# A graph layer with a recurrent last part: the gates' input products move into the first round of the recurrence, and o's products move ahead of the identity products

## The chip, the core and the metric

The kernel runs on one core of a Trainium2 chip. The metric is the device time of one execution in microseconds (us). Before the change it is 1476.96 us, the median of three runs (1476.86 to 1479.36).

## What is computed

The layer takes 2500 nodes of width 256 and a list of edges. It normalizes the nodes, adds a three-layer edge convolution and a linear attention to them, and then runs a recurrence over the nodes as one sequence. Only that last part is touched by the change. With `x` the normalized rows (`xt` in time order), it is:

```python
xi, xg, xo = xt @ U_i + b_i, xt @ U_c + b_c, xt @ U_o + b_o
def step(carry, xs):
    h, c = carry
    i_t = sigmoid(xi_t + h @ V_i)
    g_t = tanh(xg_t + h @ V_c)
    o_t = sigmoid(xo_t + h @ V_o)
    c_new = h * c + i_t * g_t
    h_new = o_t * tanh(c_new)
    return (h_new, c_new), h_new
```

The forget gate is computed by the reference and not used. The result of the layer is the nodes plus `h` of every step.

## The kernel before, in words

The sequence is padded to 2560 rows and cut into 32 chunks of 80 rows (`CH`, `L`). All 32 chunks are stepped at once, so one step works on 32 columns for each half of the width. A round is one pass over the 80 steps. Round 0 starts at step 8 (`SKIP`) from zero states, so it has 72 steps. Rounds 1 to 3 have 80 steps each and start every chunk from the end of the chunk before it in the round before; after round 3 a flag decides whether more rounds are needed, and in the runs shown none are. Round 0 is `full=False`, the others are `full=True`. In a full round only the difference of the new and the old `h` is multiplied in the step itself, and the products with the old `h` (`preload_old`, 24 matmuls, L1408) are laid into the banks one step ahead.

Ahead of the recurrence stands the gate stage. For each of 20 row tiles VectorE normalizes (L1024), TensorE transposes (L1371) and ScalarE copies to `hT` (L581). Then, for eight spans of 320 rows, six blocks `b` (two halves of the gates i, c, o) are multiplied by `U` in f32 (L1383), ScalarE adds the bias and stores the sum in fp16 (L589), and VectorE stores what fp16 left over (L1032). `gate_input_order` interleaves transposes and spans. The sums lie in `xg` as [part, block, chunk, step], so the 64 values of one step stand 162 bytes apart. Copies of step 0 are kept in slot `L` (L1056). A few memsets on VectorE (L1037 to L1045), the split of `V` into two fp16 parts (L1047, L1050) and a warm-up Sigmoid on ScalarE (L595) stand in the same stage.

In a step TensorE waits for the new `h` (`new_done`), and then issues in this order: four products for gate c (`add(2)`, `add(3)`), four for i, the six identity products that lay the gates' sums of the next step into its banks (`preload`, L1398), a wait for `h_kept`, four products for o (L1422), and in a full round the 24 of `preload_old`. ScalarE takes tanh of c (L603), sigmoid of i (L605), sigmoid of o (L608) and tanh of the cell (L611), in that order. VectorE forms h times c (L1074), the new cell by a scan (L1079), in a full round `old_h` (L1085), then the new `h` (L1088 in a full round, L1093 in round 0; this is `new_done`), its f32 copy (L1095) and the kept row (L1098, which is `h_kept`). Every engine runs its own list in its own order, joined by semaphores; there is no planner.

Of the kernel before, what the change touches and what calls it, by code (L numbers as in the profile page):

```python
# [5 lines left out]
FP16 = mybir.dt.float16  # L6
# [8 lines left out]
def graph_layer_kernel(nc, x, src, dst, W0, b0, W1, b1, W2, b2, Wf, bf, Wqkv, Wout, gamma,  # L15
# [61 lines left out]
    TC = 4  # L77
# [7 lines left out]
    with ctx:  # L85
# [117 lines left out]
        o1 = (L + 1) * 3 * GW  # L203
        xg = at32[:, 0:o1].bitcast(FP16).rearrange("p (q b c t) -> p q b c t", q=2, b=3 * KH, c=CH)
# [54 lines left out]
        u_loaded v_loaded gb_loaded g_done g_stored g_rest g_wrap ident_done v_hi v_lo st_init  # L259
# [64 lines left out]
        TW = TC * L  # L324

        def gate_columns(s, b, q):

            return xg[:, q, b, TC * s:TC * s + TC, 0:L]

        def gate_input_order(transpose, gates):  # L330

            t = 0
            for s in range(-1, NP // TW):
                while t < min(NT, -(-(s + 2) * TW // P)):
                    transpose(t)
                    t += 1
                if s >= 0:
                    gates(s)
# [156 lines left out]

        @block.scalar
        def _(act):
# [81 lines left out]
            def copy_transposed(t):  # L579
# [4 lines left out]
            def store_gates(s):  # L584

                for b in range(3 * KH):
                    n = s * 3 * KH + b
                    act.wait_ge(S["g_done"], n + 1)
                    nc.scalar.activation(gate_columns(s, b, 0), ps[n % 4][:, 0:TW].rearrange("p (c t) -> p c t", c=TC),  # L589
                                         ACT.Identity, bias=gcol[:, b // KH, b % KH:b % KH + 1]) \  # L590
                        .then_inc(S["g_stored"], 1)

            gate_input_order(copy_transposed, store_gates)
            act.wait_ge(S["warm_done"], 1)
            nc.scalar.activation(warm[:, 0:1], warm[:, 1:2], ACT.Sigmoid)  # L595


            def steps(r, first, end, full):
                with act.Fori(first // UN, end // UN) as j:
                    n = r * L + j * UN - SKIP  # L600
                    for u in range(UN):
                        act.wait_ge(S["cg_done"], n + (u + 1))
                        nc.scalar.activation(factors[:, :, 1], ps[2 + u % 2][:, 0:GW], ACT.Tanh)  # L603
                        act.wait_ge(S["ci_done"], n + (u + 1))
                        nc.scalar.activation(terms[:, :, 0], ps[u % 2][:, 0:GW], ACT.Sigmoid) \  # L605
                            .then_inc(S["gi_done"], 1)
                        act.wait_ge(S["co_done"], n + (u + 1))
                        nc.scalar.activation(go, ps[4 + u % 2][:, 0:GW].rearrange("p (k c) -> p k c", k=KH),  # L608
                                             ACT.Sigmoid)
                        act.wait_ge(S["c_done"], n + (u + 1))  # L610
                        nc.scalar.activation(tc, cell[:, (u + 1) % 2].rearrange("p (k c) -> p k c", k=KH), ACT.Tanh,  # L611
                                             scale=-1.0).then_inc(S["tc_done"], 1)
# [5 lines left out]
        def _(dve):  # L618
# [408 lines left out]
            def gate_rests(s):  # L1027

                for b in range(3 * KH):
                    n = s * 3 * KH + b  # L1030
                    dve.wait_ge(S["g_stored"], n + 1)
                    nc.vector.scalar_tensor_tensor(  # L1032
                        out=gate_columns(s, b, 1), in0=ps[n % 4][:, 0:TW].rearrange("p (c t) -> p c t", c=TC),
                        scalar=gcol[:, b // KH, b % KH:b % KH + 1], in1=gate_columns(s, b, 0),
                        op0=ALU.add, op1=ALU.subtract).then_inc(S["g_rest"], 1)
                if s == 3:
                    nc.vector.memset(warm[:, :], 0.0).then_inc(S["warm_done"], 1)  # L1037
                    nc.vector.memset(st[:, 15 * GW:o2 + S2], 0.0).then_inc(S["st_init"], 1)
                    nc.vector.memset(cell0, 0.0).then_inc(S["st_init"], 1)
                    nc.vector.memset(h0, 0.0).then_inc(S["st_init"], 1)  # L1040
                    nc.vector.memset(rows_h[:, :, 0:SKIP + 1, :], 0.0).then_inc(S["st_init"], 1)
                if s == 4:
                    nc.vector.memset(before[:, :, :, SKIP], 0.0).then_inc(S["st_init"], 1)
                    nc.vector.memset(rows_h[:, :, L, 0:1], 0.0).then_inc(S["st_init"], 1)
                    nc.vector.memset(hist[:, :, 0:1], 0.0).then_inc(S["st_init"], 1)  # L1045
                    dve.wait_ge(S["v_loaded"], 48)
                    nc.vector.tensor_scalar(Vhi, Vraw, -1.0, None, ALU.mult).then_inc(S["v_hi"], 1)  # L1047
                if s == 5:
# [3 lines left out]

# [12 lines left out]
            def steps(r, first, end, full):  # L1065
                with dve.Fori(first // UN, end // UN) as j:
                    n = r * L + j * UN - SKIP
                    for u in range(UN):
# [27 lines left out]
                        if full:  # L1096
                            dve.wait_ge(S["preloaded"], m + (u + 1))
# [397 lines left out]
```

## Time and profile before

| What | Value |
|---|---|
| Runs, median of three | 1476.96 us |
| Profiled execution, whole | 1477.87 us |
| Its span, first to last instruction | 1476.2 us |
| TensorE busy | 1222.8 us (83%) |
| VectorE busy | 835.7 us (57%) |
| ScalarE busy | 413.9 us (28%) |
| Mean granted TensorE clock | 0.728 of full speed |

The page gives the busy time of each engine over the span, a strip of 40 slices with the granted clock, the costliest groups of instructions, and the chain of work that ended last. In the strip, TensorE's clock stands at 9 tenths or more in most slices up to the recurrence and at 5 tenths in all slices of it. The busy time of TensorE counts a matmul from its issue to the modelled end of its last row, so matmuls overlap and a busy engine is not a full one. The timeline shows single instructions with their starts; there the order on each engine and the waits between them can be followed.

### The profile page before, as it was taken

What the parts mean: (1) busy time and instruction counts of PE and PEld (TensorE: products, weight loads), DVE (VectorE), ACT (ScalarE), POOL (GpSimd) and SP (SyncE); (2) the same over time, 40 slices, a digit from 0 to 9 for tenths busy, and PEclk for the clock granted to TensorE, in tenths of its full rate; (3) what the DMA queues carried; (4) which work ended last, traced back from release to release, by engine and by line L of the source; (5) the groups of instructions that cost most, each with busy time, mean ns of one, the idle gap of its engine ahead of it and who ended that gap; (6) DMA issues with size and microseconds to landing.
All of it is one profiled execution on the core that took longest, in us unless ns stands there. A gap on an engine that the chain in (4) does not pass through costs nothing.

```text
span 1476.2 us, 39820 instructions
## 1 busy us (share of the span) xinstructions
PE 1222.8 (83%) x14447; PEld 852.2 (58%) x14447; DVE 835.7 (57%) x2691; ACT 413.9 (28%) x1661; POOL 23.9 (2%) x40
## 2 busy tenths in 40 slices
PE   4878886799999999998776666888888888888886
PEld 2445545544444444445555555777777777777774
DVE  5577799844333232127455555666666666666665
ACT  2233337500110011001443333333333333333331
POOL 1031000000000000000000000000000000000000
PEclk9988985599999999999995555555555555555556
DMA  6000000000000000001000000000000000000002
GB/s 185 1 1 0 1 15 1 1 0 1 7 8 0 0 0 0 0 0 43 1 0 1 0 0 0 2 0 0 0 2 2 0 0 0 2 1 0 0 0 72
DMA packets 14754, 12.97 MB, mean 9 GB/s; under 512 B 2168, under 2 KB 14428, under 8 KB 14684
## 3 DMA queue, kind: packets, MB, share of 16 engines
q1 hardware_dynamic: 14684, 11.99, 2.7%
q8 instruction: 49, 0.80, 0.2%
q14 instruction: 21, 0.17, 0.0%
HBM read 9.43 MB, written 2.56 MB: 8 GB/s over the span
## 4 chain that ended last, share of the span: by engine, by line
PE 63%; DVE 21%; ACT 8%; issue 6%; DVEq 0%; DMA 0%; ACTq 0%
PE bank L1339 17%; PE bank L1398 15%; PE bank L1422 11%; PE bank L1154 8%; DVE Yp L1088 7%; ACT Yp L611 5%; DVE rz L915 5%; PE bank L1383 4%; PE bank L1359 3%; PE bank L1239 1%; DVE Yp L1093 1%; ACT Yp L608 1%; DVE AT L806 1%; PE bank L1185 1%; DVE X L882 1%
## 5 line engine op out<-in xcount | busy, mean ns | idle before, releaser
L1422 PE MATMUL bank<-Yp,rz 128*128 128x32 f16 x3744 | 214.9, 191 | 141.8 <-DVE Yp L1088 88.3
L1422 PEld LDWEIGHTS bank<-Yp,rz 128*128 128x128 f16 x3744 | 185.5, 109 | 174.6 <-DVE Yp L1088 113.5
L1398 PE MATMUL bank<-AT,ident_h 128*128 (+1 forms) x1878 | 279.2, 299 | 2.2 <-DVE AT L1056 2.2
L1339 PE MATMUL bank<-AT,Yp 128*128 (+2 forms) x1200 | 258.6, 377 | 2.4 <-DVE Yp L874 2.4
L1339 PEld LDWEIGHTS bank<-AT,Yp 128*128 (+1 forms) x1200 | 117.5, 98 | 144.8 <-issue 11.3
L1398 PEld LDWEIGHTS bank<-AT,ident_h 128*128 128x128 f16 x1878 | 176.9, 107 | 26.4 <-DVE AT L1056 2.7
L1408 PE MATMUL bank<-Yp,Wd 128*128 (+1 forms) x2880 | 186.0, 188 | 0.0
L1408 PE MATMUL bank<-Yp,rz 128*128 (+1 forms) x2880 | 185.9, 188 | 0.0
L1079 DVE TENSOR_TENSOR_SCAN Yp<-Yp 128x128 f32<-128x128 f32 x312 | 132.6, 425 | 88.3 <-ACT Yp L605 87.1
L1088 DVE TENSOR_TENSOR_SCAN Yp<-Yp 128x132 f16<-128x132 f32 x240 | 103.9, 433 | 127.5 <-ACT Yp L611 127.5
L1408 PEld LDWEIGHTS bank<-Yp,Wd 128*128 128x128 f16 x2880 | 165.7, 103 | 0.0
L1408 PEld LDWEIGHTS bank<-Yp,rz 128*128 128x128 f16 x2880 | 165.7, 103 | 0.0
L603 ACT ACTIVATE Yp<-bank 128x64 f32<-128x64 f32 x312 | 71.7, 230 | 267.5 <-PE bank L1422 267.5
L1154 PE MATMUL bank<-Wcat,hT 128*128 128x512 f32 (+1 forms) x320 | 124.9, 546 | 3.9 <-DVE X L882 3.9
L994 DVE SCALAR_TENSOR_TENSOR tmp<-bank,scale,rz 128x512 f32<-128x512 f32 (+1 forms) x30 | 20.9, 738 | 188.8 <-PE bank L1339 188.8
L608 ACT ACTIVATE Yp<-bank 128x64 f32<-128x64 f32 x312 | 71.6, 230 | 188.4 <-PE bank L1422 188.4
L571 ACT ACTIVATE hT<-tmp 128x512 f32<-128x512 f32 (+1 forms) x30 | 18.7, 624 | 301.8 <-DVE tmp L1005 301.3
L1154 PEld LDWEIGHTS bank<-Wcat,hT 128*128 128x128 f32 x320 | 56.8, 189 | 71.2 <-issue 38.5
L1074 DVE SCALAR_TENSOR_TENSOR Yp<-AT,Yp 128x64 f32<-128x64 f32 x312 | 82.5, 264 | 6.1 <-issue 3.4
L611 ACT ACTIVATE Yp<-Yp 128x64 f32<-128x64 f32 x312 | 79.3, 254 | 1.3 <-DVE Yp L1079 1.3
L1095 DVE TENSOR_TENSOR AT<-Yp 128x64 f32 x312 | 77.8, 249 | 0.3 <-issue 0.3
L1300 PE MATMUL bank<-rz 128*128 128x80 f16 x630 | 48.3, 267 | 27.5 <-DVE rz L915 27.5
(196 smaller groups left out, 1282.2 us busy)
## 6 DMA issues: line engine op xcount, KB each, us to landing
out<-X SPq DMA_DIRECT2D x4, 512.0 KB
X<-in_x SPq DMA_DIRECT2D x3, 640.0 KB, 6.0
Wcat<-in_L_gnn_Wf SPq DMA_DIRECT2D x4, 256.0 KB, 4.2
AT<-in_L_mix_Wqkv SPq DMA_DIRECT2D x1, 768.0 KB, 8.5
Wcat<-in_L_gnn_W SPq DMA_DIRECT2D x3, 256.0 KB, 5.1
Wd<-in_L_gnn_W SPq DMA_DIRECT2D x3, 256.0 KB, 5.7
AT<-in_src SPq DMA_DIRECT2D x1, 640.0 KB
AT<-in_dst SPq DMA_DIRECT2D x1, 640.0 KB
```

Source lines behind the costliest of these rows:

```text
L608: nc.scalar.activation(go, ps[4 + u % 2][:, 0:GW].rearrange("p (k c) -> p k c", k=KH), ACT.Sigmoid)
L611: nc.scalar.activation(tc, cell[:, (u + 1) % 2].rearrange("p (k c) -> p k c", k=KH), ACT.Tanh, scale=-1.0).then_inc(S["tc_done"], 1)
L915: nc.vector.tensor_tensor(hot[:, n % 2].rearrange("p g (n o) -> p g n o", o=2), halves(iota[:, :], w // 2), pair[:, g_, :].unsqueeze(2).to ...
L1074: nc.vector.scalar_tensor_tensor(out=kc(terms[:, :, 1]), in0=h_in, scalar=-1.0, in1=kc(cell[:, now]), op0=ALU.mult, op1=ALU.mult) \
L1079: nc.vector.tensor_tensor_scan(pairs[:, new].rearrange("p n o -> p (n o)"), factors.rearrange("p n o -> p (n o)"), terms.rearrange("p n o ...
L1088: nc.vector.tensor_tensor_scan(news[:, new], factors_h.rearrange("p n o -> p (n o)"), terms_h.rearrange("p n o -> p (n o)"), 0.0, ALU.mult ...
L1095: nc.vector.tensor_tensor(h_out, go, tc, ALU.mult).then_inc(S["h_f32"], 1)
L1154: ins = nc.tensor.matmul(bank[:, off:off + w.shape[2]], hT[:, k, col(t)], w[:, k, :], start=(k == 0), stop=(k == KH - 1))
L1339: ins = nc.tensor.matmul(ps[base + k][:, 0:w], lhs, rhs, start=start and part == 0, stop=stop and part == 1)
L1398: nc.tensor.matmul(ps[2 * g + u % 2][:, 0:GW].rearrange("p (b c) -> p b c", b=KH), ident_h[:, :], part, start=q == 0, stop=False, skip_gro ...
L1408: ins = nc.tensor.matmul(bank[:, o:o + CH], w[:, k, col(b)], rows_h[:, k, ds(row, 1), first:first + CH] .rearrange("p t c -> p (t c)"), st ...
L1422: ins = nc.tensor.matmul(bank[:, o:o + CH], Vhi[:, k, col(b)], chunks(new_h[u % 2], 1, shift)[:, k], start=False, stop=k == KH - 1, skip_g ...
```

## The change

The gate stage keeps the 20 transposes, which now run in one go, and the six blocks of one span only: the eight steps 8 to 15. The blocks of the other steps are computed in round 0: in each iteration of eight steps, steps `u` = 0 to 5 carry one block for the next eight steps each (in the last iteration, for steps 0 to 7). A block is now two f32 matmuls of 256 columns, which read `hT` in runs of eight values, one run for each chunk, and go to banks 6 and 7 in turn. ScalarE stores the block of step `u` at the end of that step; VectorE stores the rest in step `u` + 1, behind the scan of the cell. `xg` is now [part, step, block, chunk], so that the 64 values of a step lie side by side, and slot `L` and its copies are gone. Seven memsets go from VectorE to GpSimd, where they wait for the last aggregation. In every step o's four products stand ahead of the identity products; the wait for `h_kept` goes from TensorE to ScalarE, ahead of o's sigmoid, and in full rounds TensorE waits for it ahead of `preload_old`. On ScalarE and VectorE the last iteration of round 0 is written out beside the loop.

```diff
-        xg = at32[:, 0:o1].bitcast(FP16).rearrange("p (q b c t) -> p q b c t", q=2, b=3 * KH, c=CH)
+        xg = at32[:, 0:o1].bitcast(FP16).rearrange("p (q t b c) -> p q t b c", q=2, b=3 * KH, c=CH)
...
+        def gate_columns(first, b, q):
+            return xg[:, q, ds(first, UN), b, :]
+        def gate_sums(b):
+            return ps[6 + b % 2][:, 0:CH * UN].rearrange("p (c t) -> p t c", t=UN)
...
+            pool.wait_ge(S["agg_done"], LAYERS * NC)
+            nc.gpsimd.memset(st[:, 15 * GW:o2 + S2], 0.0).then_inc(S["st_init"], 1)
...
 @block.scalar
+            for t in range(NT):
                 act.wait_ge(S["xt2_done"], t + 1)
                 nc.scalar.copy(hT[:, :, col(t)], ps[4 + t % 2][:, 0:D].rearrange("p (k n) -> p k n", k=KH)) \
                     .then_inc(S["xt2_copied"], 1)
...
+            def store_gates(m, first, b):
+                act.wait_ge(S["g_done"], m + 1)
+                nc.scalar.activation(gate_columns(first, b, 0), gate_sums(b), ACT.Identity,
+                                     bias=gcol[:, b // KH, b % KH:b % KH + 1]).then_inc(S["g_stored"], 1)
+            for b in range(GB):
+                store_gates(b, SKIP, b)
...
+                act.wait_ge(S["co_done"], n + (u + 1))
+                act.wait_ge(S["h_kept"], n + (u + 1))
+                nc.scalar.activation(go, ps[4 + u % 2][:, 0:GW].rearrange("p (k c) -> p k c", k=KH), ACT.Sigmoid)
+                act.wait_ge(S["c_done"], n + (u + 1))
+                nc.scalar.activation(tc, cell[:, (u + 1) % 2].rearrange("p (k c) -> p k c", k=KH), ACT.Tanh,
+                                     scale=-1.0).then_inc(S["tc_done"], 1)
+                if gates_of is not None and u < GB:
+                    store_gates(j * GB + u, gates_of, u)
...
 @block.vector
+            for t in range(NT):
+                normalized(t)
+            nc.vector.memset(warm[:, :], 0.0).then_inc(S["warm_done"], 1)
+            dve.wait_ge(S["v_loaded"], 48)
+            nc.vector.tensor_scalar(Vhi, Vraw, -1.0, None, ALU.mult).then_inc(S["v_hi"], 1)
+            def gate_rests(m, first, b):
+                dve.wait_ge(S["g_stored"], m + 1)
+                nc.vector.scalar_tensor_tensor(out=gate_columns(first, b, 1), in0=gate_sums(b),
+                                               scalar=gcol[:, b // KH, b % KH:b % KH + 1],
+                                               in1=gate_columns(first, b, 0), op0=ALU.add, op1=ALU.subtract) \
+                    .then_inc(S["g_rest"], 1)
+            for b in range(GB):
+                gate_rests(b, SKIP, b)
+                if b == 1:
                     dve.wait_ge(S["v_hi"], 1)
                     nc.vector.scalar_tensor_tensor(out=Vlo, in0=Vraw, scalar=-1.0, in1=Vhi, op0=ALU.mult,
                                                    op1=ALU.subtract).then_inc(S["v_lo"], 1)
-            for q in range(2):
-                nc.vector.tensor_copy(xg[:, q, :, :, L], xg[:, q, :, :, 0]).then_inc(S["g_wrap"], 1)
...
+                                             0.0, ALU.mult, ALU.add).then_inc(S["c_done"], 1)
+                if gates_of is not None and 1 <= u <= GB:
+                    gate_rests(j * GB + (u - 1), gates_of, u - 1)
...
 @block.tensor
+            def gate_products(m, first, b):
+                if isinstance(m, int) and m < 2:
+                    pe.wait_ge(S["xt2_copied"], NT)
+                    pe.wait_ge(S["u_loaded"], 48)
+                else:
+                    pe.wait_ge(S["g_rest"], m - 1)
+                for k in range(KH):
+                    ins = nc.tensor.matmul(ps[6 + b % 2][:, 0:CH * UN].rearrange("p (c t) -> p c t", t=UN),
+                                           Ucat[:, k, col(b)],
+                                           hT[:, k, :].rearrange("p (c t) -> p c t", t=L)[:, :, ds(first, UN)],
+                                           start=(k == 0), stop=(k == KH - 1))
+                ins.then_inc(S["g_done"], 1)
+            for b in range(GB):
+                gate_products(b, SKIP, b)
+            pe.wait_ge(S["g_rest"], GB)
             pe.wait_ge(S["v_lo"], 1)
...
-                        part = xg[:, q, g * KH:(g + 1) * KH, :, ds(t, 1)].rearrange("p b c t -> p b (c t)")
+                        part = xg[:, q, ds(t, 1), g * KH:(g + 1) * KH, :].rearrange("p t b c -> p (t b c)")
...
                 add(0)
                 add(1).then_inc(S["ci_done"], 1)
-                preload(u + 1, t)
-                pe.wait_ge(S["h_kept"], n + (u + 1))
                 add(4)
                 add(5).then_inc(S["co_done"], 1)
+                if gates_of is not None and u == UN - 1:
+                    pe.wait_ge(S["g_rest"], j * GB + GB)
+                preload(u + 1, 0 if wrap else t)
+                if gates_of is not None and u < GB:
+                    gate_products(j * GB + u, gates_of, u)
                 if full:
+                    pe.wait_ge(S["h_kept"], n + (u + 1))
                     if wrap:
                         preload_old(u + 1, L, 0)
```

## Rows read from the trace of the kernel before

**Rows 1.** Busy time by stage: stretch, its length, busy by engine, clock, DMA.
```profile
694.45:773.08 78.63, 62.00 (x233) 41.44 (x233) 38.15 (x80) 34.10 (x70) 0.00 (x0) 0.96 0.04 14
773.79:916.34 142.55, 89.05 (x1298) 74.43 (x1296) 82.26 (x359) 52.26 (x288) 0.00 (x0) 0.51 0.00 0
916.34:1456.03 539.69, 451.05 (x10080) 409.19 (x10080) 340.75 (x1450) 173.15 (x960) 0.00 (x0) 0.50 0.00 1
```

**Rows 2.** The new h's instruction by line: count, ns min/median/max, first and last start.
```profile
L1093 DVE TENSOR_TENSOR Yp<-Yp x72: 233/236/240, 775.4 to 916.0; 128x64 f16<-128x64 f32 x72
...
L1088 DVE TENSOR_TENSOR_SCAN Yp<-Yp x240: 432/433/435, 918.6 to 1455.6; 128x132 f16<-128x132 f32 x120
```

**Rows 3.** Timeline of a step of a full round: start, us, engine, line.
```profile
1002.00 0.40 PE L1422 MATMUL bank<-Yp,rz 128*128 128x32 f16 x8 [0.36 <-DVE Yp L1088]
...
1002.23 0.89 PE L1398 MATMUL bank<-AT,ident_h 128*128 x6
...
1002.70 0.42 DVE L1079 TENSOR_TENSOR_SCAN Yp<-Yp 128x128 f32<-128x128 f32 x1 [0.30 <-ACT Yp L605]
...
1002.94 0.29 PE L1422 MATMUL bank<-Yp,rz 128*128 128x32 f16 x4
...
1003.26 0.23 ACT L608 ACTIVATE Yp<-bank 128x64 f32<-128x64 f32 x1 [0.60 <-PE bank L1422]
...
1003.38 0.26 ACT L611 ACTIVATE Yp<-Yp 128x64 f32<-128x64 f32 x1
...
1003.74 0.43 DVE L1088 TENSOR_TENSOR_SCAN Yp<-Yp 128x132 f16<-128x132 f32 x1 [0.53 <-ACT Yp L611]
...
1004.21 0.22 DVE L1098 TENSOR_TENSOR Yp<-Yp 128x64 f32 x1
...
1004.24 0.40 PE L1422 MATMUL bank<-Yp,rz 128*128 128x32 f16 x8 [0.37 <-DVE Yp L1088]
```

**Rows 4.** Timeline of the first step of round 1, VectorE and ScalarE.
```profile
917.76 0.42 DVE L1079 TENSOR_TENSOR_SCAN Yp<-Yp 128x128 f32<-128x128 f32 x1
...
918.22 0.26 ACT L611 ACTIVATE Yp<-Yp 128x64 f32<-128x64 f32 x1 [0.37 <-DVE Yp L1079]
```

**Rows 5.** Timeline of a step of round 0, VectorE and ScalarE.
```profile
778.45 0.42 DVE L1079 TENSOR_TENSOR_SCAN Yp<-Yp 128x128 f32<-128x128 f32 x1 [0.30 <-ACT Yp L605]
...
779.14 0.25 ACT L611 ACTIVATE Yp<-Yp 128x64 f32<-128x64 f32 x1
...
779.42 0.23 DVE L1093 TENSOR_TENSOR Yp<-Yp 128x64 f16<-128x64 f32 x1 [0.54 <-ACT Yp L611]
```

**Rows 6.** Timeline of the gate stage and the first products behind it.
```profile
694.45 1.12 PE L1371 MATMUL bank<-ident,Yp 128*128 128x128 f32 x4 [2.82 <-DVE Yp L1024]
...
736.99 6.63 PE L1383 MATMUL bank<-hT,Wcat 128*128 128x320 f32 x24
...
771.44 1.28 ACT L595 ACT_TABLE_LOAD   x1
...
773.08 0.89 PE L1398 MATMUL bank<-AT,ident_h 128*128 128x64 f16 x6 [2.23 <-DVE AT L1056]
...
773.79 0.38 PE L1422 MATMUL bank<-Yp,rz 128*128 128x32 f16 x8
```

**Rows 7.** Timeline of the last transposes at the kernel's end, VectorE.
```profile
1465.10 7.51 DVE L1132 TENSOR_TENSOR X<-X,bank 128x256 f32<-128x256 f32 x16 [0.35 <-PE bank L1469]
```

**Rows 8.** Single lines: count, ns min/median/max, first and last start, shapes.
```profile
L550 ACT ACTIVATE Yp<-bank,scale x60: 457/474/476, 176.5 to 567.0; 128x256 f16<-128x256 f32 x60
...
L874 DVE SCALAR_TENSOR_TENSOR Yp<-bank,scale,Yp x60: 476/484/485, 178.1 to 567.5; 128x256 f16<-128x256 f32 x60
...
L1050 DVE SCALAR_TENSOR_TENSOR Wd<-rz x1: 1751/1751/1751, 755.0 to 755.0; 128x1536 f16<-128x1536 f32 x1
```

**Rows 9.** Busy time and clock of two short stretches, columns as in rows 1.
```profile
700.00:703.00 3.00, 3.00 (x11) 2.09 (x10) 1.11 (x2) 1.31 (x3) 0.00 (x0) 0.86 0.00 0
...
775.00:778.00 3.00, 1.54 (x27) 1.20 (x28) 1.67 (x9) 1.09 (x6) 0.00 (x0) 0.65 0.02 5
```

More of the change, by code:

```diff
@@ L322, in rounds @@
             eng.nop()
[L324 to L338, printed above, removed]
+        GB = 3 * KH
+        def gate_columns(first, b, q):
+            return xg[:, q, ds(first, UN), b, :]
+        def gate_sums(b):
+            return ps[6 + b % 2][:, 0:CH * UN].rearrange("p (c t) -> p t c", t=UN)
         @block.sync
@@ L582, in copy_transposed @@
                     .then_inc(S["xt2_copied"], 1)
[L584 to L593, printed above, removed]
@@ new lines, in steps @@
+            def steps(r, first, end, full):
+                lo, hi = first // UN, end // UN
+                if not full:
+                    with act.Fori(lo, hi - 1) as j:
+                        for u in range(UN):
+                            body(r, j, u, j * UN + UN)
+                    for u in range(UN):
+                        body(r, hi - 1, u, 0)
+                    return
+                with act.Fori(lo, hi) as j:
+                    for u in range(UN):
+                        body(r, j, u)
@@ new lines, in steps @@
+            def steps(r, first, end, full):
+                lo, hi = first // UN, end // UN
+                if not full:
+                    with dve.Fori(lo, hi - 1) as j:
+                        for u in range(UN):
+                            body(r, j, u, False, j * UN + UN)
+                    for u in range(UN):
+                        body(r, hi - 1, u, False, 0)
+                    return
+                with dve.Fori(lo, hi) as j:
+                    for u in range(UN):
+                        body(r, j, u, True)
@@ L1412, in preload_old, with step @@
                 ins.then_inc(S["preloaded"], 1)
-            def step(r, j, u, full, shift=0, wrap=False):
+            def step(r, j, u, full, shift=0, wrap=False, gates_of=None):
                 n = r * L + j * UN - SKIP
@@ L1443, in steps @@
                 lo, hi = first // UN, end // UN
-                if full:
+                if not full:
+                    with pe.Fori(lo, hi - 1) as j:
+                        for u in range(UN):
+                            step(r, j, u, False, gates_of=j * UN + UN)
                     for u in range(UN):
-                        step(r, 0, u, True, shift=u == 0)
-                    lo, hi = 1, hi - 1
-                with pe.Fori(lo, hi) as j:
+                        step(r, hi - 1, u, False, wrap=u == UN - 1, gates_of=0)
+                    return
+                for u in range(UN):
+                    step(r, 0, u, True, shift=u == 0)
+                with pe.Fori(1, hi - 1) as j:
                     for u in range(UN):
-                        step(r, j, u, full)
-                if full:
-                    for u in range(UN):
-                        step(r, hi, u, True, wrap=u == UN - 1)
+                        step(r, j, u, True)
+                for u in range(UN):
+                    step(r, hi - 1, u, True, wrap=u == UN - 1)
             def after(r, look):
```

133 lines of the change are left out of this document (46 added, 87 removed).

## The prediction, made before the result was known

> **What bounds the kernel now.** I read the page's strip first: TensorE's clock is full nearly everywhere up to the recurrence and half in all of it. Then the busy time by stage [rows 1]. The gate stage takes 78.6 us, with TensorE busy for 62 of them at full clock. Round 0 takes 142.6 us and the three full rounds 539.7 us, both at clock 0.50 to 0.51, which is 1.2 of the 2.4 GHz. By the counts of the new h [rows 2] round 0 has 72 steps and the full rounds 240. A step is 142.55 / 72 = 1.98 us in round 0 and 539.69 / 240 = 2.25 us in a full round.
>
> What sets a step is seen in the timeline [rows 3]. I call S the start of c's products (1002.00). The 12 products with the new h need little time, but six identity products stand in between: they begin at S + 0.23, and o's four come at S + 0.94, 0.71 us later. So o's sigmoid starts at S + 1.26 (its row names o's products as what it waited for) and the cell's tanh right behind it at S + 1.38. The scan of the cell, which the tanh needs, had begun at S + 0.70 and ended at S + 1.12. Scan start to tanh start is 0.68 us here. Where the scan is the later one, in the first step of a full round [rows 4], it is 918.22 − 917.76 = 0.46 us. So o's path is late by 0.22 us in every full step. In round 0 the same distance is 779.14 − 778.45 = 0.69 us [rows 5], late by 0.23 us.
>
> **Part 1, o's products ahead.** Nothing is added; the order changes. C's and i's products and the two first activations stay where they are. O's products then start at S + 0.23 and are through TensorE before S + 0.6, so o's sigmoid can run behind i's and is done at about S + 0.8, ahead of the tanh at S + 0.70 + 0.46 = S + 1.16. The scan is what is late next, and the gain is the 0.22 to 0.23 us above. The new wait on ScalarE is for the kept row of the step before, which ends at 1004.21 + 0.22, that is 0.19 us behind the next S (1004.24) [rows 3]. Behind the wait stand o's sigmoid and the cell's tanh, and VectorE behind them, but it is over some 0.35 us before o's products are. TensorE has room: 12 products at about 0.03 us (eight in 0.23 us [rows 3]), at most 0.71 for the identity products and 24 x 0.03 for the old ones make 1.8 us in a step of 2.02 us. Three of the 240 steps open a round and already run by the scan [rows 4]: 237 x 0.23 = 54.5 us. From below: half of that if o's sigmoid still came late in some steps; from above: 57 us, or some 5 us more if the clock rose in the rounds.
>
> **Part 2, the identity products read side by side.** They take 118 ns each at half clock (0.71 / 6 [rows 3]) and the same at full clock (773.79 − 773.08 = 0.71 us for six [rows 6], in the stretch before the clock fell), so the read and not the array sets this. Side by side I bound one between 29 ns (a product of 32 values, above) and 118 ns and take 53, twice 27: 0.32 us for six. With part 1 this is off the path; it only makes room on TensorE.
>
> The Trainium skill (SBUF — State Buffer, Specifications (TRN2)) says that a 16-byte line wants at least two hits for full bandwidth. A stride of 162 bytes never hits a line twice, the new layout does, so the rule and the two rows agree on part 2; it would let the gate products' reads, in runs of eight f32, go at full rate. Against the change speaks another sentence (Advanced Engine Details and Errata, PSUM Cachelines): any access pattern that is not contiguous slows matmuls significantly. By the first the sum below stands; by the second it is the first rival.
>
> **Part 3, the gate stage.** It runs now from 694.45 to 773.08 us [rows 1, 6]. What stays is 20 transposes and six blocks. A transposed pair takes 1.12 us cold [rows 6], with the handover some 0.63 us a tile; warm, the nearest row is the transposes at the kernel's end, 7.51 / 16 = 0.47 us a tile [rows 7]. I take six cold and 14 warm: 10.4 us, and 0.7 us for the last copy, to 705.5. A block of 320 columns took (6.63 − 0.17) / 6 = 1.08 us at full clock [rows 6], so one of 256 takes 0.86 us. ScalarE's store is 0.47 us and VectorE's rest 0.48 us (256 columns from a bank to fp16 [rows 8]). Two banks make block b wait for the rest of b − 2. ScalarE first loads the Sigmoid table (1.28 us [rows 6]) and V's second part (1.75 us [rows 8]) stands between the rests of blocks 1 and 2. Laid out by hand: store 0 ends at 707.5, rest 1 at 708.5, V's part at 710.2, block 5 at 712.4, rest 5 at 713.6. The first identity product then starts at 713.6 instead of 773.08: 59.5 us gone. If all transposes run cold and so do the blocks, 53; with nothing cold, 61. The seven memsets now on GpSimd start once the last aggregation is over, ahead of this stage, and nothing waits for them for tens of us: no cost, and a few us if they lost that cover.
>
> **Part 4, the blocks inside round 0.** Of the 72 steps, 54 carry a block and 18 don't. Without a block a step is 1.98 − 0.23 = 1.75 us. With one, TensorE has 0.35 + 0.32 + 0.86 = 1.53 us at full clock and 0.35 + 0.32 + 1.73 = 2.40 us at half. At full clock the chain of the step is the longer one. The block is done at about S + 1.7; the store of 0.47 us begins there and reaches into the next step, whose tanh of c is due at S + 1.75 + 0.32: it comes some 0.05 us late, and all of ScalarE's step behind it. VectorE's rest of 0.48 us stands behind the scan, which ends at S + 1.12, and the new h is due at S + 0.70 + 779.42 − 778.45 − 0.23 = S + 1.44 [rows 5], so the rest can push it by up to 0.15 us. I take 1.85 us at full clock. At half clock TensorE itself is the bound, 2.40 us.
>
> The clock is the open size. It fell to half in 775 to 778 (mean 0.65 [rows 9]), after the blocks had ended (ScalarE, done with the last one, loads its table at 771.44 [rows 6]) and two thin steps had run; and it rose in 700 to 703 (mean 0.86 [rows 9]), in the first dense blocks behind the transposes from 694.45 on [rows 6]. Six steps with blocks are dense; the two without leave some 4 us of thin work (three steps less one block). Always full: 54 x 1.85 + 18 x 1.75 = 131.4 us. Falling in every iteration, with two blocks cold each time: 9 x (2 x 2.40 + 4 x 1.85 + 2 x 1.75) = 141.3. Always half: 161. I take 138: 4.5 us gone, between 11 gained and 18 lost.
>
> **Sum.** 59.5 + 4.5 + 54.5 = 118.5 us, so the span goes from 1476.2 to 1357.7. Outside the span lay 1477.87 − 1476.2 = 1.67 us: 1359.4 for the profiled execution, which stands 0.9 us above the median of the runs (1476.96). For the median I say 1358.
>
> **Rivals.**
> Blocks cold in all of round 0: each thin stretch lets the clock fall and the dense one is not enough to lift it. For it: all of the recurrence runs at half clock although TensorE counts as busy 84% of it in the full rounds [rows 1]. Against it: at 2.40 us TensorE would be busy without a gap for six steps, and every gapless stretch I saw ended at full clock. Time 1358 + 161 − 138 = 1381.
> The full rounds gain nothing, because o's sigmoid is held by something else, the wait for the kept row or ScalarE's own order. For it: the wait stands now on an engine of the path. Against it: its margin of 0.35 us. Time 1358 + 54.5 = 1412.
> Slower: the blocks' strided read of `hT` is the bound. If each value of a run cost what it costs the identity products, 118 / 64 = 1.85 ns, and f32 goes four times through the array (320 columns in 0.54 us is four times 320 at 2.4 GHz), a block is 2 x 256 x 4 x 1.85 ns = 3.8 us. A step with it is 4.5 us, round 0 272 us and the gate stage 17 us longer: 1358 + 134 + 17 = 1509. It decides from a block of about 3.2 us on. Against it: the products with h read every second fp16 value at 0.03 us [rows 3], so a short stride is free, and a run of eight is denser.
>
> **How the numbers follow.** The forecast 0.78, cold blocks 0.12, no gain in the full rounds 0.05, the slow read 0.05. The forecast's own cases reach from 1340 (all parts at their upper end, and a clock that rises) to 1376. With the cold case, 1338 to 1392 leaves out about 2 in 10. Repeats of the kernel differ by up to 0.2%, which is what I count as no change: faster 0.94, same 0.01, slower 0.05.
>
> **What would show it.** Part 1: in a full step the cell's tanh waits for the scan and starts 0.46 us behind its start; the step is 2.02 us; o's sigmoid starts before S + 0.7. Part 2: six identity products in about 0.32 us. Part 3: the first step at about 714 us. Part 4: steps 0 to 5 of an iteration at 1.85 us where the clock is full and 2.40 where it is half, round 0 between 131 and 142 us. The forecast is wrong if a block takes over 1.8 us, if ScalarE sits at o's sigmoid for the kept row, or if VectorE's rest holds the new h by more than 0.2 us.

## The result, and the profile after

The changed kernel takes 1375.58 us, the median of four runs (1372.24 to 1375.86); the kernel before, run beside it, 1478.16 us. The ratio is 0.930, with a 95% interval of 0.928 to 0.932. The forecast was 1358 us with a range of 1338 to 1392: the time lies in the range, 17.6 us above the number, and four of the terms are to be corrected.

The changed kernel's busy time by stage comes first. Columns as in [rows 1]; the stretches run from the first transpose to the first identity product (gate stage), from there to the first product with the old `h` (round 0), and from there to the last one (full rounds).

```profile
695.42:717.36 21.94, 18.86 (x65) 11.01 (x65) 12.77 (x28) 11.59 (x28) 0.00 (x0) 0.69 0.16 51
717.36:865.03 147.67, 127.72 (x1537) 98.60 (x1538) 99.76 (x417) 72.53 (x344) 0.00 (x0) 0.88 0.00 0
865.03:1351.10 486.07, 422.03 (x10066) 376.65 (x10063) 339.20 (x1445) 173.55 (x960) 0.00 (x0) 0.50 0.00 1
```

The kernel before, cut at the same three places, had 78.7, 144.3 and 538.1 us (that is [rows 1] with slightly different ends, cut to 0.1 us). So the gate stage gave 56.8 us, the full rounds 52.0, and round 0 took 3.4 back: 105.4 us. The span fell by 1476.2 − 1374.2 = 102.0. The stage began 1.0 us later in this execution, and what follows the last product took 23.1 instead of 20.7 us. No edit lies in either part, and both differ from execution to execution: over all executions below the first transpose starts between 688.6 and 695.6 us, and the end takes 20.7 to 23.5 (e8 aside, which runs a fourth full round). That is why the parts are compared by their lengths in the trace from here on.

A full round's step, from the timeline (start, duration, engine, line; what the engine waited for stands in brackets). L1439 are the products with the new `h`, L1416 the identity products, L1425 those with the old `h`, L601, L603, L606 and L608 tanh of c, the two sigmoids and tanh of the cell, L1078 the scan, L1089 the new `h`:

```profile
1001.02 0.50 PE L1439 MATMUL bank<-Yp,rz 128*128 128x32 f16 x12 [0.19 <-DVE Yp L1089]
1001.36 0.71 PE L1416 MATMUL bank<-AT,ident_h 128*128 x6
1001.57 0.23 ACT L606 ACTIVATE Yp<-bank 128x64 f32<-128x64 f32 x1
1001.72 0.42 DVE L1078 TENSOR_TENSOR_SCAN Yp<-Yp 128x128 f32<-128x128 f32 x1 [0.29 <-ACT Yp L603]
1001.98 0.20 PE L1425 MATMUL bank<-Yp,rz 128*128 x1
1002.18 0.26 ACT L608 ACTIVATE Yp<-Yp 128x64 f32<-128x64 f32 x1 [0.37 <-DVE Yp L1078]
1002.54 0.43 DVE L1089 TENSOR_TENSOR_SCAN Yp<-Yp 128x132 f16<-128x132 f32 x1 [0.31 <-ACT Yp L608]
```

All 12 products run together now. O's sigmoid starts 0.55 us after the step's first product, and the cell's tanh waits for the scan: 1002.18 − 1001.72 = 0.46 us from one start to the other, where [rows 3] had 0.68. ScalarE doesn't wait for the kept row: over all 312 steps o's sigmoid has no idle time ahead of it (busy us, mean ns, idle us before it):

```profile
L606 ACT ACTIVATE Yp<-bank 128x64 f32<-128x64 f32 x312 | 73.3, 235 | 0.0
```

But the identity products still take 1001.98 − 1001.36 = 0.62 us from their first start to the next instruction's; 0.32 was forecast.

Two steps of round 0 with a block each, at full clock. L1398 are the block's products (x4, since each of its two f32 matmuls stands as two records), L591 is ScalarE's store of a block, L1094 the new `h`:

```profile
753.89 0.67 PE L1416 MATMUL bank<-AT,ident_h 128*128 x6
...
754.47 1.13 PE L1398 MATMUL bank<-hT,Wcat 128*128 x4
...
755.02 0.23 DVE L1094 TENSOR_TENSOR Yp<-Yp 128x64 f16<-128x64 f32 x1
...
755.44 0.46 PE L1439 MATMUL bank<-Yp,rz 128*128 128x32 f16 x12
...
755.73 0.47 ACT L591 ACTIVATE AT<-bank,gcol 128x256 f32 x1 [0.74 <-PE bank L1398]
755.75 0.58 PE L1416 MATMUL bank<-AT,ident_h 128*128 x6
756.10 0.22 ACT L601 ACTIVATE Yp<-bank 128x64 f32<-128x64 f32 x1
```

The identity products hold TensorE for 0.58 us, so the block starts at 754.47 and ends some 1.1 us later. The instruction of the new `h` starts at 755.02 and ends at 755.25. Its first product starts at 755.44, without a wait of its own, since it stands behind the block: 0.42 us after that instruction's start, where a step of e8 that does wait has 0.30. The block's store starts at 755.73, just ahead of tanh of c, which starts only at 756.10, 0.66 us after the first product, where e8 has 0.31. The step pays some 0.1 us on TensorE and 0.35 on ScalarE, and the starts of L1094 in such iterations lie 1.73 and 2.2 us apart in turn, 1.97 us on average, where the forecast took 1.85.

The clock is the other cost in round 0. The strip by 3 us around one of its falls (columns as above):

```profile
780.00:783.00 3.00, 2.34 (x38) 1.87 (x37) 1.91 (x8) 1.27 (x8) 0.00 (x0) 1.00 0.00 0
783.00:786.00 3.00, 3.00 (x25) 2.37 (x24) 1.50 (x7) 1.25 (x6) 0.00 (x0) 0.51 0.00 0
786.00:789.00 3.00, 2.67 (x38) 1.83 (x37) 2.05 (x11) 1.62 (x7) 0.00 (x0) 0.92 0.00 0
```

TensorE's timeline of the two steps in it:

```profile
781.60 0.47 PE L1439 MATMUL bank<-Yp,rz 128*128 128x32 f16 x12 [0.63 <-DVE Yp L1094]
...
784.10 0.53 PE L1439 MATMUL bank<-Yp,rz 128*128 128x32 f16 x12
784.47 0.48 PE L1416 MATMUL bank<-AT,ident_h 128*128 x6
784.77 1.96 PE L1398 MATMUL bank<-hT,Wcat 128*128 x4
786.56 0.46 PE L1439 MATMUL bank<-Yp,rz 128*128 128x32 f16 x12
```

The steps that begin at 777.89 and 779.88 carry no block; from about 783 the granted clock is at its lower level, 1.2 GHz, and the two steps with a block there take 2.5 us each (781.60 to 784.10 to 786.56). This happens in seven of the nine iterations.

### The profile page after: what moved, and what is told of

Same layout as the page of the kernel before. It is cut to its first block, busy times and chain, and to the rows that moved or that the text cites. A ratio compares the mean times of both kernels' runs of the same rounds, so it can differ in the third digit from the quotient of the medians.

```text
span 1374.2 us, 40416 instructions
## 1 busy us (share of the span) xinstructions
PE 1190.9 (87%) x14495; PEld 814.5 (59%) x14495; DVE 826.6 (60%) x2694; ACT 412.2 (30%) x1673; POOL 25.8 (2%) x47
## 4 chain that ended last, share of the span: by engine, by line
PE 48%; DVE 31%; ACT 13%; issue 7%; DVEq 1%; DMA 0%; ACTq 0%
PE bank L1352 19%; PE bank L1167 9%; DVE Yp L1078 8%; DVE Yp L1089 7%; PE bank L1439 6%; DVE rz L927 5%; ACT Yp L608 5%; ACT Yp L603 4%; PE bank L1398 4%; PE bank L1372 4%; ACT Yp L601 3%; PE bank L1252 1%; PE bank L1416 1%; DVE AT L1048 1%; PE bank L1198 1%
## 5 line engine op out<-in xcount | busy, mean ns | idle before, releaser
L1439 PE MATMUL bank<-Yp,rz 128*128 128x32 f16 x3744 | 155.0, 187 | 83.8 <-DVE Yp L1089 63.4
L1425 PE MATMUL bank<-Yp,rz 128*128 (+1 forms) x2880 | 204.5, 191 | 0.0
L1352 PEld LDWEIGHTS bank<-AT,Yp 128*128 (+1 forms) x1200 | 117.4, 98 | 144.3 <-issue 10.5
L1439 PEld LDWEIGHTS bank<-Yp,rz 128*128 128x128 f16 x3744 | 125.4, 103 | 127.6 <-DVE Yp L1089 89.0
L1416 PE MATMUL bank<-AT,ident_h 128*128 (+1 forms) x1878 | 200.0, 225 | 1.1 <-DVE AT L1048 1.1
L1425 PE MATMUL bank<-Yp,Wd 128*128 (+1 forms) x2880 | 199.7, 188 | 0.0
L1078 DVE TENSOR_TENSOR_SCAN Yp<-Yp 128x128 f32<-128x128 f32 x312 | 132.4, 425 | 106.4 <-ACT Yp L603 102.8
L1425 PEld LDWEIGHTS bank<-Yp,rz 128*128 128x128 f16 x2880 | 178.1, 104 | 7.4 <-issue 0.2
L1425 PEld LDWEIGHTS bank<-Yp,Wd 128*128 128x128 f16 x2880 | 181.4, 106 | 0.0
L1416 PEld LDWEIGHTS bank<-AT,ident_h 128*128 128x128 f16 x1878 | 147.6, 106 | 19.1 <-DVE AT L1048 1.5
L1089 DVE TENSOR_TENSOR_SCAN Yp<-Yp 128x132 f16<-128x132 f32 x240 | 103.8, 433 | 74.3 <-ACT Yp L608 74.3
L601 ACT ACTIVATE Yp<-bank 128x64 f32<-128x64 f32 x312 | 71.1, 228 | 231.9 <-PE bank L1439 231.5
L608 ACT ACTIVATE Yp<-Yp 128x64 f32<-128x64 f32 x312 | 82.1, 263 | 121.5 <-DVE Yp L1078 121.5
L1167 PEld LDWEIGHTS bank<-Wcat,hT 128*128 128x128 f32 x320 | 56.8, 189 | 71.2 <-issue 38.5
L1398 PE MATMUL bank<-hT,Wcat 128*128 (+1 forms) x240 | 79.2, 462 | 1.6 <-DVE AT L1048 0.9
L1095 DVE TENSOR_TENSOR AT<-Yp 128x64 f32 (+1 forms) x312 | 77.4, 248 | 0.0
L606 ACT ACTIVATE Yp<-bank 128x64 f32<-128x64 f32 x312 | 73.3, 235 | 0.0
```

What stands on the lines that cost most here:

```text
L1078: nc.vector.tensor_tensor_scan(pairs[:, new].rearrange("p n o -> p (n o)"), factors.rearrange("p n o -> p (n o)"), terms.rearrange("p n o ...
L1089: nc.vector.tensor_tensor_scan(news[:, new], factors_h.rearrange("p n o -> p (n o)"), terms_h.rearrange("p n o -> p (n o)"), 0.0, ALU.mult ...
L1095: nc.vector.tensor_tensor(h_out, go, tc, ALU.mult).then_inc(S["h_f32"], 1)
L1167: ins = nc.tensor.matmul(bank[:, off:off + w.shape[2]], hT[:, k, col(t)], w[:, k, :], start=(k == 0), stop=(k == KH - 1))
L1352: ins = nc.tensor.matmul(ps[base + k][:, 0:w], lhs, rhs, start=start and part == 0, stop=stop and part == 1)
L1398: ins = nc.tensor.matmul(ps[6 + b % 2][:, 0:CH * UN].rearrange("p (c t) -> p c t", t=UN), Ucat[:, k, col(b)], hT[:, k, :].rearrange("p (c ...
```

## Experiments

The stretches of every kernel below, cut at the same places of its own trace, in us:

| Kernel | Gate stage | Round 0 | Full rounds |
|---|---|---|---|
| before | 78.7 | 144.3 | 538.1 |
| after | 21.9 | 147.7 | 486.1 |
| e1, order alone | 86.5 | 130.1 | 487.0 |
| e2, layout alone | 119.6 | 136.3 | 503.5 |
| e3, both, stage as before | 119.8 | 129.2 | 485.4 |
| e4, round 0 written out | 19.6 | 133.6 | 486.0 |
| e5, spare products | 21.8 | 139.3 | 486.2 |
| e6, e4 and e5 together | 21.9 | 127.6 | 486.0 |
| e7, o's products back | 21.9 | 145.5 | 503.5 |
| e8, constant addresses | 22.6 | 132.7 | (other work) |

**e1: the kernel before, with the new order alone.**

```diff
-                preload(u + 1, t)
-                pe.wait_ge(S["h_kept"], n + (u + 1))
                 add(4)
                 add(5).then_inc(S["co_done"], 1)
+                preload(u + 1, t)
                 if full:
+                    pe.wait_ge(S["h_kept"], n + (u + 1))
```

ScalarE waits for `h_kept` ahead of o's sigmoid, as in the change.

> The kernel before with o's products ahead of the identity products and the wait for the kept row on ScalarE; gate stage and layout as before. Theory: o's path was late by 0.22 to 0.23 us in all steps but the first of a round; 237 x 0.22 + 72 x 0.23 = 69 us gone, 1478 to about 1409, the cell's tanh waits for the scan in every step, and six identity products still take 0.71 us. Rival (the gain in the steps came from the layout, which shortens the identity products): under 15 us gone, o's sigmoid still what the tanh follows.

Measured: 1411.91 us, ratio 0.955 (0.951 to 0.958). The full rounds lost 51.1 us and round 0 14.2. The gate stage, which has no edit, was 7.8 us longer in the profiled execution, with a clock of 0.88 instead of 0.96. What ScalarE waits for ahead of the cell's tanh (L612 there) and ahead of o's sigmoid (L609), from the groups by line:

```profile
L612 ACT ACTIVATE Yp<-Yp 128x64 f32<-128x64 f32 x312 | 81.9, 263 | 123.6 <-DVE Yp L1080 123.6
L609 ACT ACTIVATE Yp<-bank 128x64 f32<-128x64 f32 x312 | 73.3, 235 | 0.0
```

Ahead of the tanh all of its waiting is for the scan (L1080), and ahead of o's sigmoid there is none. So the expected 1409 held within 3 us, the order alone gives nearly the whole gain of the full rounds (51.1 of 52.0), and the wait for the kept row costs nothing.

**e2: the kernel before, with the layout by step alone.**

```diff
-        xg = ....rearrange("p (q b c t) -> p q b c t", q=2, b=3 * KH, c=CH)
+        xg = ....rearrange("p (q t b c) -> p q t b c", q=2, b=3 * KH, c=CH)
...
-            return xg[:, q, b, TC * s:TC * s + TC, 0:L]
+            return xg[:, q, 0:L, b, TC * s:TC * s + TC].rearrange("p t c -> p c t")
...
```

The copies of slot `L` and the identity products' reads change to match.

> The kernel before with the gates' sums stored by step, order and gate stage as before. Theory: in the rounds' loops six identity products go from 0.71 to about 0.62 us, as the trace of the changed kernel shows in its loop, and to 0.32 where the steps are written out; so o's path is late by 0.13 instead of 0.22 in the loop and not at all in the 48 written-out steps: about 30 us gone (20 to 35), near 1448; the strided stores of the gate stage add up to 5. Rival (layout does it all): 60 us or more gone.

Measured: 1474.95 us, ratio 0.997 (0.995 to 0.999). All expectations missed: the full rounds gained 34.6 us and round 0 8.0, and the gate stage lost 40.9 of it. The two stores of that stage by line (busy us, mean ns of a record):

```profile
L1032 DVE SCALAR_TENSOR_TENSOR AT<-bank,gcol,AT 128x320 f16<-128x320 f32 x48 | 72.7, 1769 | 34.6 <-ACT AT L589 34.6
L589 ACT ACTIVATE AT<-bank,gcol 128x320 f16<-128x320 f32 x48 | 72.0, 1873 | 14.5 <-PE bank L1383 14.4
```

A record of a store of 320 values, each 384 bytes from the last, lasts 1873 ns on ScalarE and 1769 on VectorE. These records overlap, so what a store costs its engine is the busy time, 72.0 / 48 = 1.50 us and 72.7 / 48 = 1.51. With 80 values side by side, in the kernel before, it was 0.53 and 0.55. In the changed kernel ScalarE stores 256 values as runs of 32 in 474 ns (median of L591), as long as 256 values side by side take in [rows 8], so the layout costs nothing there.

**e3: order and layout, stage as before.** Both edits above together.

```diff
-        xg = ....rearrange("p (q b c t) -> p q b c t", q=2, b=3 * KH, c=CH)
+        xg = ....rearrange("p (q t b c) -> p q t b c", q=2, b=3 * KH, c=CH)
...
+                        act.wait_ge(S["h_kept"], n + (u + 1))
```

> The kernel before with both, layout and order; the gate stage stays ahead of the rounds, so no block stands in round 0. Theory: as the order alone, 1409 within 4 us (the layout is off the path once the order is changed), with a step of round 0 at 1.75 us (126 us for 72) and of a full round at 2.02. The rest to the changed kernel (1375.6), some 33 us, is then what moving the blocks brings: 57 us less in the gate stage and 21 us more in round 0. Rival (round 0 is long for another reason than the blocks): round 0 at over 135 us here too.

Measured: 1451.08 us, ratio 0.981 (0.978 to 0.985), a miss for the reason found in e2: the gate stage is 119.8 us again, 41 more than before. The rounds are, within 2 us, those of the order alone (129.2 and 485.4 us), and the rival falls: without blocks round 0 is not over 135 us. The two edits remove the same stall; their gains don't add up.

**e4: the kernel after, with TensorE's round 0 written out instead of a loop.**

```diff
-                    with pe.Fori(lo, hi - 1) as j:
+                    for j in range(lo, hi - 1):
```

> The changed kernel with all of round 0 written out on TensorE instead of a loop over eight steps; ScalarE and VectorE keep their loops. Theory: in the loop the six identity products take 0.68 us even at full clock, since their addresses stand in registers, so the block ends late and its store holds ScalarE's next step (1.97 us a step with a block; 1.73 in the iteration that is written out). Written out, they take 0.33 us and a step with a block at full clock 1.73 to 1.78: round 0 from 147 to between 126 (clock full) and 138 us (clock falls in each iteration), 1355 to 1366 in all. Rival (the clock's falls alone make round 0 long): within 3 us of 1375.6. Rival (ScalarE's store is too long wherever it stands): steps with a block stay at 1.95 us.

Measured: 1358.28 us, ratio 0.919 (0.915 to 0.922). Round 0 falls from 147.7 to 133.6 us. That is inside the expected 126 to 138, and the total inside 1355 to 1366. From their first start to what follows them the six identity products take 0.17 us at full clock (753.72 to 753.89 in its timeline) and 0.29 at half. Eight steps at full clock take 14.2 us instead of 15.4. The gate stage is 2.3 us shorter at a clock of 0.83, and the first transpose stands at 688.6, so not all of the 17 us is the loop's. Nor is all of round 0's 14.1: its clock is 0.92 here and 0.88 in the changed kernel. e5 and e6 compare the two at 1.00.

**e7: the kernel after, with o's products back behind the identity products in the full rounds.**

```diff
+                if full:
+                    preload(u + 1, 0 if wrap else t)
                 add(4)
                 add(5).then_inc(S["co_done"], 1)
...
-                preload(u + 1, 0 if wrap else t)
+                if not full:
+                    preload(u + 1, 0 if wrap else t)
```

> The kernel after, with o's four products put back behind the six identity products in the full rounds alone; the layout by step, the merged stage and round 0 stay. Order alone had taken 66 us off the kernel before and layout alone 42 us off its rounds, both together 68 in the rounds, so the two overlap. Theory: with the layout by step the identity products in a loop take some 0.7 us instead of about 1.0, so o's products come late by less, and putting them back costs about 68 - 42 = 26 us: some 1402 us (1396 to 1408), with tanh waiting for o's sigmoid again. Rival: the two gains are independent and it costs the 54.5 us that the forecast counted: 1430. Second rival: with the layout by step the order no longer matters: 1374 to 1380.

Measured: 1386.86 us, ratio 0.939 (0.936 to 0.942). None of the three numbers was met. The full rounds take 503.5 us, as with the layout alone (e2), 17.4 more than after. My 26 had counted round 0's share too, which this edit leaves alone. A step of it, from the timeline:

```profile
1001.48 0.78 PE L1416 MATMUL bank<-AT,ident_h 128*128 x6
...
1001.95 0.42 DVE L1078 TENSOR_TENSOR_SCAN Yp<-Yp 128x128 f32<-128x128 f32 x1 [0.31 <-ACT Yp L603]
...
1002.07 0.30 PE L1439 MATMUL bank<-Yp,rz 128*128 128x32 f16 x4
...
1002.40 0.23 ACT L606 ACTIVATE Yp<-bank 128x64 f32<-128x64 f32 x1 [0.49 <-PE bank L1439]
...
1002.52 0.25 ACT L608 ACTIVATE Yp<-Yp 128x64 f32<-128x64 f32 x1
```

O's products come 0.59 us after the identity products' start, not 0.71, and the tanh 1002.52 − 1001.95 = 0.57 us after the scan's start, between the 0.46 of the scan and the 0.68 of [rows 3].

**e8: the kernel after, with constant addresses for the identity products of round 0.** The loop, the blocks and their addresses stay; the sums of round 0 get the input products of the gate stage's eight steps again and again. With these other numbers the recurrence needs a fourth full round (3840 instead of 2880 products of each kind at L1425), so its total says nothing; its round 0 can be compared.

```diff
-                        part = xg[:, q, ds(t, 1), g * KH:...]
+                        part = xg[:, q, ds(t, 1) if fixed is None else slice(fixed, fixed + 1), g * KH:...]
...
-                preload(u + 1, 0 if wrap else t)
+                preload(u + 1, 0 if wrap else t, None if full else SKIP + (u + 1) % UN)
```

> The kernel after, but in round 0 the identity products read the eight steps of the gate stage again and again, at addresses that are constants; the loop, the gate blocks and their register addresses stay. So the input products of the later steps are left out of the sums of round 0. Theory: it is the products' own register address that spaces them at 94 ns in the loop (0.68 us for six), so six take 0.33 us here, the block's matmuls and its store come earlier, and round 0 falls from 146.9 us to 133 to 138 us, as written out: 1361 to 1367 us. Rival: it is the loop as such (other register work of the step, or fetching), so the products stay at 0.68 us: 1372 to 1377.

Measured: 1565.09 us with the fourth round; round 0 in 132.7 us. I had not foreseen the fourth round, so both totals fail. Round 0 came out just below the expected 133 to 138, and the rival, by which the products stay at 0.68 us, falls; they take 0.17 where 0.33 were expected. A step with a block in this loop, and the register operations of the identity products' line (count, ns min/median/max, first and last start):

```profile
749.98 0.33 PE L1416 MATMUL bank<-AT,ident_h 128*128 128x64 f16 x6
...
750.15 1.11 PE L1398 MATMUL bank<-hT,Wcat 128*128 x4
...
751.38 0.47 ACT L591 ACTIVATE AT<-bank,gcol 128x256 f32 x1 [0.26 <-PE bank L1398]
751.45 0.47 PE L1439 MATMUL bank<-Yp,rz 128*128 128x32 f16 x12 [0.19 <-DVE Yp L1094]
...
751.76 0.22 ACT L601 ACTIVATE Yp<-bank 128x64 f32<-128x64 f32 x1
...
L1416 PEldq FUSED_REGOPS  x1536: 46/46/65, 865.8 to 1485.8; - x192
```

In the same loop the six take 0.17 us (28 ns each) instead of 0.58, the block ends earlier, its store begins 0.07 us before the step's first product instead of 0.29 after it, tanh of c starts 0.31 us after that product instead of 0.66, and TensorE waits for the new `h` again. The register operations on this line now begin at 865.8, in the full rounds; the changed kernel has the same count, 1536, in three full rounds and the loop of round 0, 384 = 64 x 6 of them there: one for each identity product. So the products' own register address spaces them, and not the loop. The starts of these register operations show how: in each kernel here they lie 123 ns apart at the least. Products that have caught up with them come 123 ns apart too (754.114, 754.237 and 754.361 in the changed kernel). Where a block at the lower clock holds TensorE up, the operations are done before the products' turn, and six take 0.30 us in the same loop (784.47 to 784.77 above).

**e5: the kernel after, with spare products in the steps without a block.** Nothing reads what they write.

```diff
+                if gates_of is not None and u >= GB:
+                    if u == GB:
+                        pe.wait_ge(S["g_rest"], j * GB + GB - 1)
+                    for k in range(KH):
+                        nc.tensor.matmul(ps[6 + u % 2][:, 0:CH * UN], Ucat[:, k, col(u - GB)],
+                                         hT[:, k, 0:CH * UN], start=(k == 0), stop=(k == KH - 1))
```

> The kernel after, with two spare f32 products of 256 columns added on TensorE in each of the steps u = 6 and 7 of round 0, which have no gate block, into banks that the block stage uses; nothing reads them. Theory: the granted clock falls in these iterations where TensorE has little to do, and each of the 7 falls in the trace of after costs about 2 x 0.5 us; with TensorE kept busy the falls stay away and round 0 gets 5 to 7 us shorter: 1368 to 1371 us, clock 1.0 throughout round 0. Rival: the added products (about 0.55 us) stand in the way of the next step and cost 9 x 2 x 0.2 = 4 us: 1379 us. Second rival: the clock falls as before and nothing changes: 1374 to 1377.

Measured: 1362.95 us, ratio 0.922 (0.920 to 0.924). The busy time of its round 0 shows the clock at full throughout:

```profile
713.50:852.80 139.30, 132.96 (x1608) 103.19 (x1609) 99.88 (x416) 72.54 (x344) 0.00 (x0) 1.00 0.00 0
```

Round 0 is 8.4 us shorter, where 5 to 7 were expected, and the total lies below the 1368 to 1371. The gate stage began 3.8 us earlier in this execution, which I can't put down to the edit. That the 8.4 us go with the clock is borne out by e7, whose round 0 has the changed kernel's code: 145.5 us at a clock of 0.91, between 147.7 at 0.88 and 139.3 at 1.00. More work on TensorE made the kernel faster.

**e6: written out, with the spare products.** The diffs of e4 and e5 together.

```diff
-                    with pe.Fori(lo, hi - 1) as j:
+                    for j in range(lo, hi - 1):
...
+                if gates_of is not None and u >= GB:
...
```

> TensorE's round 0 written out (1358.3 us) and the spare products in the steps u = 6 and 7. In the trace of the written-out kernel the clock falls 5 times in round 0, and the steps there are 1.7, 1.0, 0.9, 1.0 and 0.8 us longer than the 1.75 us of the others, 5.3 us in sum. Theory: the spare products keep the clock up, and 4 to 6 us go: 1353 us (1350 to 1356). Rival: the products stand in the way or the clock falls nevertheless: 1357 to 1362.

Measured: 1352.18 us, ratio 0.914 (0.912 to 0.916), the best of all: 23 us below the changed kernel. Round 0 takes 127.6 us, and each iteration inside it 14.2 us, that is 1.77 us a step with the blocks in it:

```profile
715.10:842.70 127.60, 115.78 (x1607) 83.36 (x1608) 99.79 (x416) 72.62 (x344) 0.00 (x0) 1.00 0.01 2
```

Against e5, with the clock at 1.00 in both, writing the loop out is worth 139.3 − 127.6 = 11.7 us of round 0.

## Where the prediction held and where it failed

The sum of 118.5 us was 16.5 above the 102.0 measured in the spans: 7.9 in round 0, 2.7 in the gate stage, 2.5 in the full rounds, and 3.4 that no edit touches (1.0 ahead of the stage, 2.4 behind the recurrence). All four have one sign, and the time stands at the upper end of the forecast's own cases (1340 to 1376).

**Part 1** held. 52.0 us against 54.5 went in the full rounds. The sum had taken 0.23 us a step, which is round 0's; with the 0.22 read from [rows 3] it would have been 237 x 0.22 = 52.1. The scan is what is late next, at 0.46 us, and the step is 486.07 / 240 = 2.03 us, where 2.02 was forecast. e1 shows the gain with nothing else changed. With the layout by step in place, though, the order is worth only 17.4 us (e7), because the layout alone takes 34.6 off the same stall (e2).

**Part 2** failed in its size. The taken value of 0.32 us for six is not met in the loops: from their first start to the next instruction's it is 0.60 us in the full rounds and 0.59 ahead of the blocks of round 0 (medians; 0.24 to 0.75 there). With constant addresses they take 0.17 us at full clock, near the lower bound of 29 ns each, and 0.29 at half clock. The step that failed is the price of 53 ns a product, taken between the array and the read alone: it left out the register address, which the loop's products need and the written-out ones don't. The rows couldn't separate the two in a full step, where the six took 0.71 us; but [rows 6] had the same 0.71 us in a written-out place, so "the read and not the array sets this" was right of the kernel before. Once the read was cheap the address was next. I said that this part is off the path; in the full rounds that is so, in round 0 it isn't.

**Part 3** came to 56.8 us of 59.5. The stage took 21.9 us instead of 19.2. The step that was off is the clock: I had the transposes start cold and grow warm and the blocks run at full clock, but it falls under the transposes (0.69 on average in the stage) and is still low when the blocks begin at 707.35:

```profile
705.00:708.00 3.00, 2.54 (x9) 1.41 (x9) 1.71 (x4) 2.17 (x5) 0.00 (x0) 0.50 0.02 5
708.00:711.00 3.00, 3.00 (x9) 2.34 (x8) 0.48 (x1) 1.28 (x3) 0.00 (x0) 0.50 0.00 0
```

From the first transpose to the first block there are 707.35 − 695.42 = 11.9 us where 11.1 were taken, and from there to the first identity product 10.0 where 8.1 were. In e4, with a clock of 0.83, these are 11.4 and 8.2 us: the hand layout of the blocks was right for a full clock.

**Part 4** is the term that was mis-sized: 4.5 us were to go and 3.4 were added, and 147.7 us lie outside the 131 to 142 that were named for round 0. Its two prices can be read apart now. The step with a block at full clock is 1.97 us in the loop instead of 1.85, through the register addresses of Part 2; an iteration at full clock takes 15.4 us where 14.6 were taken. With constant or written-out addresses the same block costs almost nothing: 14.2 us an iteration, 1.73 to 1.79 us a step, below the forecast. VectorE's rest, for which up to 0.15 us were allowed, doesn't hold the new `h`: in round 0 that starts 0.29 to 0.31 us after the cell's tanh, and 0.28 in [rows 5]. And the clock falls in seven of nine iterations, which costs 8.4 us (e5 against after); 138 had stood for 6.6 us of it. That the two thin steps let the clock fall is shown by e5, which fills them and nothing else; that the dense steps lift it again is in the strip above (0.51 to 0.92 within 6 us).

**The rivals.** Cold blocks throughout (1381) would have been nearer in time than the forecast, but not by its mechanism: the clock of round 0 is 0.88, not 0.5. Ten of the 54 blocks, at the lower clock, do hold TensorE for 1.79 to 1.86 us, about the 1.8 us named as a sign; at full clock it is some 1.0. The gain of the full rounds came. The slow strided read is dead; the products of a block, and below them the f32 products elsewhere, whose shortest have 256 columns side by side (count, ns min/median/max):

```profile
L1398 PE MATMUL bank<-hT,Wcat x240: 379/379/792, 707.4 to 860.6; 128*128 x96, 128*128 128x256 f32 x24
...
L1167 PE MATMUL bank<-Wcat,hT x320: 379/592/697, 176.1 to 692.2; 128*128 128x512 f32 x120, 128*128 128x256 f32 x40
```

Both stand at 379 ns, so runs of eight f32 cost nothing here. The prediction set a sentence of the Trainium skill (Advanced Engine Details and Errata, PSUM Cachelines) against this read, that any access pattern which is not contiguous slows matmuls. That sentence stands under the lines of PSUM, and the blocks read `hT` from SBUF and write their bank in order, so it was no ground for this rival. No run here shows it either way. The rule of the Trainium skill on two hits in a 16-byte line (SBUF — State Buffer, Specifications (TRN2)) does bear on these reads. The trace agrees with it in both layouts: 118 ns an identity product at a stride of 162 bytes, 28 ns side by side with a constant address.

In the kernel before, the read at 162 bytes and the register address don't add up: six products take 0.71 us in its loops and in its written-out steps alike. With the read made cheap and the address kept (the loops of e2's full rounds) they take 0.57 us, and 0.29 us in the written-out steps there. The register operations are recorded ahead of their products, so the two run side by side; that the slower one then sets the pace is read from these times.

Open: the changes of 2 to 8 us in stages without an edit, which follow the clock in e1 and e4, were not traced to a cause.

## What to carry to other kernels

Price a product in a loop by a row from a loop: an address in a register can cost more than the product itself (123 ns against 28 here), and writing out the loop of one hot stage, or a constant address, takes it away. Work that is moved into the gaps of a chain must be priced with the instructions ahead of it on its engine, because what ends late there holds the next step on two engines at once, here TensorE's products and ScalarE's store. Two edits that remove the same stall must not be summed, and a layout that helps the reader is to be priced at the writer too.

## What the runs showed of the hardware that was not expected

- Matmuls with a register address are held by their register operations, each recorded with 46 ns (60 for the first of a step) and starting at least 123 ns after the one before; six matmuls take some 0.6 us in these loops (medians 0.59 and 0.60). The same ones with constant addresses take 0.17 us, 28 ns apart, at full clock.
- An fp16 store with each value 384 bytes from the last keeps ScalarE and VectorE busy for 4.7 ns a value (72.0 and 72.7 us for 48 x 320); in runs of 80 it was 1.7 on both.
- Spare products in two thin steps of eight kept the granted clock at 1.00 through 139 us, and took 8.4 us off the stage that they were added to.
